# A token mixer with a routed low-rank layer on one Trainium2 core: fewer routing instructions on VectorE, and the scaled low-rank row split into fp16 parts before it is turned

## Chip, cores and metric

One core of one Trainium2 chip. The time is device microseconds of one execution; of several runs the median is given. The span is the time from the first to the last instruction in the profile.

## What is computed

For each of 64 batches of 256 tokens and 1024 channels, all in fp32:

```
k = layernorm(x);  v = ctx
x1 = x + wkv(w, u, k, v)              # a decaying sum over time, channel by channel
z  = layernorm(x1)
logits = z @ gate_w.T                 # 8 experts
top-2 of softmax(logits), renormalised, times 16 -> wmat[token, expert]
h  = z @ A.T                          # 8 experts x 16 ranks = 128 columns
hw = h * wmat (each expert's 16 columns by its weight)
out = x1 + z @ W.T + hw @ B           # 1024 x 1024, and 128 x 1024
```

Here `hw`, 128 tokens by 128 columns, is the scaled low-rank row. The renormalised weights of the two best experts are 1/(1+e) and e/(1+e) with e = exp(second - first).

## The kernel before

A batch has two tiles of 128 tokens (j = 0, 1). The matmuls run on fp16 pairs: each fp32 operand is a high part and the fp16 of the rest, and a product is high x high, high x low and low x high. The kernel is a pipeline over batches, written by hand for each engine: in step s each engine's queue holds work of four batches. Batch s + 1 is normalised for the first time (`first_norm` on ScalarE, called ACT; exp of the keys goes to `e_nat`, then 16 DMAs on SyncE's queue rearrange it, `move_e`). Batch s goes through the recurrence. Batch s - 1 gets its residual and second norm. Batch s - 2 (`ffn` in the code) goes through the projection, the routing and the large matmul. Batch s - 3 is stored. Steps 3 to 62 are a loop with four steps unrolled, so 15 passes and 14 jumps back; the steps before and after are written out.

A step has four quarters, q = 0 to 3, each for two of the eight channel blocks of the recurrence. In a quarter VectorE (DVE) runs two scans (L691) over `ek`, two `with_present` (L699) for `den`, two scans over `ekv`, two `with_present` for `num`, and two 32x32 stream transposes (L672) that bring in `e_t` and `v_t` of the coming quarter. GpSimd (POOL) makes `ek` (L351), `ekv` (L356), one copy (L357) and the quotient `y_t` (L363). ACT takes the reciprocal of `den` as exp of minus log (L445, L447). TensorE (PE) turns y and the normalised x by fp32 transposes (L522, L534), ACT takes x's high part (L451), DVE its low part (L720); DVE also adds the residual (L714) and evacuates the output (L706).

The part of the change is this chain, once per tile j, in the quarters q = 2j and q = 2j + 1:

- PE: `project` (L542 to L544, 24 matmuls) fills `hl_ps`: 128 columns of h and 8 of logits. It waits for the last `low_x`.
- DVE, q = 2j, woven between the recurrence's instructions so that none waits for itself: copy of the logits (L750), top-8 (L757), difference second minus first (L764), index (L766, two instructions), cast of the index (L774), 1 + e (L776), second weight (L778), mix (L785), reciprocal (L788), product `hw` (L790). ACT makes e between them (L470), as soon as the difference is there.
- PE, q = 2j + 1: after the first six of the 24 matmuls of `main` (L558 to L560) comes `turn_hw` (L550), one fp32 transpose of `hw` into PSUM. Then six matmuls, a group of four transposes, six matmuls, four transposes, six matmuls, and `lora` (L565 to L567, two halves of three matmuls).
- ACT, at the start of q = 2j + 1: `hw_hi` (L463) as fp16 from PSUM. In ACT's queue it stands behind the last work of the quarter before, which at q = 1 is the whole `first_norm` of the coming batch's tile 0 (L418 to L424, itself behind two `high_x`) and at q = 3 the `second_norm` of tile 0.
- DVE, q = 2j + 1, between `den` and the scans of `ekv`: `hw_lo` (L725), PSUM minus `hw_hi`.

Each engine executes its queue in order; `wait(engine, semaphore, count)` holds the queue. The order in PE's step is

```python
if ffn.real:
    main(ffn, j, o, range(0, 2))
    if o == 1:
        turn_hw(ffn, j)
for h in range(2):
    if ffn.real:
        main(ffn, j, o, range(2 + 2 * h, 4 + 2 * h))
```

Of the kernel before, what the change touches and what calls it, by code (L numbers as in the profile page):

```python
# [94 lines left out]
def wkv_ffn(nc, x, ctx_in, w, u, W, gate_w, A, B, out):  # L95
# [29 lines left out]
    with ExitStack() as stack:  # L125
# [6 lines left out]
        def sem(name):  # L132
# [21 lines left out]
        hw_hi = sb("hw_hi", [P, P], F16)  # L154
        hw_lo = sb("hw_lo", [P, P], F16)
# [8 lines left out]
        ident = sb("ident", [P, P])  # L164
        wu_row = sb("wu_row", [CH, 2, P])
# [19 lines left out]
        logits = sb("logits", [P, NE])  # L185
# [13 lines left out]
        hwt_ps = hl_ps[:, 2 * AG:2 * AG + P]  # L199
# [14 lines left out]
            x_turned hi_ready lo_ready hl_ready route d_ready e2_ready second_ready mixed  # L214
            hw_ready hwt_turned hwhi_ready hwlo_ready out_summed out_ready""".split()
# [119 lines left out]
        def _(pool):  # L335
# [42 lines left out]
        def _(act):  # L378
            nc.scalar.preload_act_table_set("natural_log_exp_and_others")
            act.wait_ge(S["eps_ready"], 1)  # L380
# [108 lines left out]
        def _(pe):  # L489
# [57 lines left out]
            def turn_hw(b, j):  # L547
                wait(pe, S["hw_ready"], b.count(2, j + 1))
                wait(pe, S["hwlo_ready"], b.count(2, j))
                nc.tensor.transpose(hwt_ps, hw[:, :], ident[:, :]).then_inc(S["hwt_turned"], 1)  # L550
# [11 lines left out]
            def lora(b, j, o):  # L562
                at = slice(o * HALF, o * HALF + HALF)
                wait(pe, S["hwlo_ready"], b.count(2, j + 1))
# [5 lines left out]
            def step(s):  # L570
                ffn = s.ago(2)
                if s.loop is None and s.number == 2:
                    pe.wait_ge(S["set_split"], SETUP)
                for q in range(4):
# [26 lines left out]
        def _(dve):  # L601

            nc.vector.memset(eps[:, :], EPS).then_inc(S["eps_ready"], 1)
            nc.vector.memset(largest[:, :], 0.0).then_inc(S["maxed"], 1)
# [18 lines left out]

            dve.wait_ge(S["maxed"], 1)
# [25 lines left out]
            link(nc.vector.reciprocal(scale[:, :], power[:, :]))  # L650

# [36 lines left out]
            def sums(dst, src, q, done):  # L688

                for c in range(2):  # L690
                    nc.vector.tensor_tensor_scan(out=dst[:, c, 1:T],  # L691
# [4 lines left out]
            def with_present(dst, src, past, q, done):  # L696

                for c in range(2):
                    nc.vector.scalar_tensor_tensor(dst[:, q % 2, c, 1:T], src[:, q % 2, c, 1:T],  # L699
# [27 lines left out]
            ROUTE = 5  # L727

            def step(s):
                ffn = s.ago(2)  # L730
                for q in range(4):
# [4 lines left out]
                    def routed(n):  # L736

                        if route:
                            wait(dve, S["route"], ffn.count(2 * ROUTE, ROUTE * j + n))

# [6 lines left out]
                    if route:  # L747
                        wait(dve, S["hw_ready"], ffn.count(2, j))
                        wait(dve, S["hl_ready"], ffn.count(2, j + 1))
                        nc.vector.tensor_copy(logits[:, :], hl_ps[:, ER:AG]).then_inc(S["route"], 1)  # L750
                    n = s.count(PAIRS, q + 1)
                    routed(1)
                    if s.real:
                        wait(dve, S["ek_ready"], n)
                        sums(q_ps, ek, q, S["q_ready"])
                    if route:
                        nc.vector.max(top[:, :], logits[:, :]).then_inc(S["route"], 1)  # L757
                    if s.real:
                        wait(dve, S["q_ready"], s.count(2 * PAIRS, 2 * (q + 1)))
                        wait(dve, S["y_ready"], s.count(PAIRS, q - 1))  # L760
                        with_present(den, ek, q_ps, q, S["den_ready"])
                    if route:
                        routed(2)
# [8 lines left out]
                    if route:  # L772
                        routed(3)
                        nc.vector.tensor_copy(rt[:, 0:2], top_i[:, 0:2]).then_inc(S["route"], 1)  # L774
                        wait(dve, S["e2_ready"], ffn.count(2, j + 1))
                        nc.vector.tensor_scalar(rt[:, 4:5], rt[:, 3:4], 1.0, None, ALU.add).then_inc(S["route"], 1)  # L776
                        routed(4)
                        nc.vector.tensor_scalar(w_second[:, :], expert_ps, rt[:, 1:2], rt[:, 3:4],  # L778
                                                ALU.is_equal, ALU.mult).then_inc(S["second_ready"], 1)
                    if s.real:  # L780
                        wait(dve, S["p_ready"], s.count(2 * PAIRS, 2 * (q + 1)))
                        with_present(num, ekv, p_ps, q, S["num_ready"])
                    if route:
# [3 lines left out]
                        routed(5)  # L787
                        nc.vector.reciprocal(rt[:, 5:6], rt[:, 4:5]).then_inc(S["mixed"], 1)  # L788
                        wait(dve, S["mixed"], ffn.count(4, 2 * (j + 1)))
# [42 lines left out]
```

## Time and profile before

| | |
|---|---|
| median of 3 runs | 2203.49 us (2203.23 to 2203.9) |
| the profiled execution's own time | 2204.09 us |
| its span | 2202.0 us |
| busy, share of the span | PE 89%, DVE 94%, ACT 69%, POOL 46% |
| mean granted TensorE clock | 0.984 |

Busy time counts an instruction from start to end. Neighbouring DVE instructions overlap at their edges, so what one costs in a full queue is the distance from its start to the next one's start. A matmul's end is modelled, and matmuls are pipelined: a row of 0.38 us can be followed by the next after 0.22 us. "idle before" in brackets is the time in which the engine had nothing running, with the instruction whose end released it; "issue" stands where nothing in the profile released it.

### The profile page before, as it was taken

The numbers are of one execution on the slowest core, as the hardware profiler recorded it, in microseconds if no ns is written. First come the engines' busy times: TensorE is split into PE (matmuls) and PEld (weight loads), VectorE is DVE, ScalarE is ACT, GpSimd is POOL, SyncE is SP. The second block draws the span as 40 slices with busy tenths as digits, with TensorE's granted clock in tenths as the row PEclk, the third lists the DMA queues.
The fourth block names the chain that finished last, engine by engine and source line by source line (L and its number), as shares of the span: only waits on it lengthen the run. The fifth ranks groups of instructions, "written<-read, shape, count | busy, mean of one in ns | idle before, by whom it ended". The sixth has DMA issues, their size and how long they took to land.

```text
span 2202.0 us, 43294 instructions
## 1 busy us (share of the span) xinstructions
PE 1959.2 (89%) x12250; PEld 1129.4 (51%) x12250; DVE 2070.8 (94%) x5174; ACT 1525.0 (69%) x3097; POOL 1006.4 (46%) x1032
## 2 busy tenths in 40 slices
PE   2299999999999999999999999999999999999999
PEld 1255555555555555555555555555555555555555
DVE  5899999999999999999999999999999999999993
ACT  4667777777677677677677677777777677777752
POOL 1544444544444444444444444444444454444440
PEclk8599999999999999999999999999999999999999
DMA  7435445445445444444544544534544544444510
GB/s 191 115 86 145 116 125 143 120 123 140 127 118 138 131 117 135 133 116 134 140 119 127 143 114 128 148 110 127 146 116 124 144 115 125 143 117 125 141 58 39
DMA packets 198231, 275.42 MB, mean 125 GB/s; under 512 B 33048, under 2 KB 164120, under 8 KB 198048
## 3 DMA queue, kind: packets, MB, share of 16 engines
q1 hardware_dynamic: 198048, 273.82, 45.2%
q14 instruction: 170, 1.39, 0.2%
q8 instruction: 13, 0.21, 0.0%
HBM read 139.50 MB, written 67.11 MB: 94 GB/s over the span
## 4 chain that ended last, share of the span: by engine, by line
DVE 47%; PE 26%; issue 15%; ACT 7%; POOL 3%; SPq 1%; DVEq 1%; DMA 0%; POOLq 0%; ACTq 0%
DVE p_ps L691 8%; DVE q_ps L691 7%; PE out_ps L558 7%; PE out_ps L559 7%; PE out_ps L560 7%; DVE den L699 5%; DVE e_t L672 5%; DVE v_t L672 4%; DVE num L699 4%; DVE xb L714 4%; DVE x_parts L720 3%; POOL y_t L363 3%; DVE xb L706 2%; PE yx_ps L534 2%; PE yx_ps L522 2%
## 5 line engine op out<-in xcount | busy, mean ns | idle before, releaser
L558 PE MATMUL out_ps<-w_hi,x_parts 128*128 128x512 f16 x2048 | 777.2, 380 | 48.7 <-DVE xb L706 47.7
L559 PE MATMUL out_ps<-w_lo,x_parts 128*128 128x512 f16 x2048 | 776.4, 379 | 0.0
L560 PE MATMUL out_ps<-w_hi,x_parts 128*128 128x512 f16 x2048 | 776.3, 379 | 0.0
L351 POOL TENSOR_TENSOR ek<-e_t,grow 128x512 f32<-128x512 f32 x256 | 326.4, 1275 | 899.7 <-DVE e_t L672 899.7
L363 POOL TENSOR_TENSOR y_t<-num,den 128x510 f32<-128x510 f32 x256 | 325.3, 1271 | 188.3 <-ACT den L447 188.2
L691 DVE TENSOR_TENSOR_SCAN q_ps<-own_ps,ek 128x255 f32<-128x255 f32 x512 | 325.4, 681 | 17.1 <-POOL ek L351 2.4
L356 POOL TENSOR_TENSOR ekv<-ek,v_t 128x512 f32<-128x512 f32 x256 | 326.4, 1275 | 22.2 <-POOL ek L351 3.3
L560 PEld LDWEIGHTS out_ps<-w_hi,x_parts 128*128 128x128 f16 x2048 | 200.4, 98 | 241.9 <-issue 0.3
L691 DVE TENSOR_TENSOR_SCAN p_ps<-own_ps,ekv 128x255 f32<-128x255 f32 x512 | 322.7, 676 | 0.0
L558 PEld LDWEIGHTS out_ps<-w_hi,x_parts 128*128 128x128 f16 x2048 | 200.3, 98 | 223.8 <-DVE xb L706 62.3
L542 PE MATMUL hl_ps<-ag,x_parts 128*128 128x136 f16 x1024 | 189.2, 224 | 112.3 <-DVE x_parts L720 112.3
L559 PEld LDWEIGHTS out_ps<-w_lo,x_parts 128*128 128x128 f16 x2048 | 200.5, 98 | 159.0 <-issue 0.2
L451 ACT ACTIVATE x_parts<-yx_ps 128x512 f16<-128x512 f32 x256 | 152.6, 596 | 173.9 <-PE yx_ps L534 169.1
L470 ACT ACTIVATE rt<-rt,power 128x1 f32<-128x1 f32 x128 | 37.8, 296 | 313.9 <-DVE rt L764 313.9
L699 DVE SCALAR_TENSOR_TENSOR den<-ek,rho,q_ps 128x255 f32<-128x255 f32 x512 | 223.0, 478 | 5.5
L699 DVE SCALAR_TENSOR_TENSOR num<-ekv,rho,p_ps 128x255 f32<-128x255 f32 x512 | 221.7, 475 | 4.7
L706 DVE SCALAR_TENSOR_TENSOR xb<-out_ps,sc,xb 128x512 f32<-128x512 f32 x256 | 177.1, 732 | 24.4 <-issue 14.7
L544 PE MATMUL hl_ps<-ag,x_parts 128*128 128x136 f16 x1024 | 188.6, 223 | 0.0
L543 PE MATMUL hl_ps<-ag,x_parts 128*128 128x136 f16 x1024 | 188.6, 223 | 0.0
L672 DVE STREAM_TRANSPOSE e_t<-e_quad 128x512 f32<-128x512 f32 x256 | 180.3, 704 | 8.1 <-DMA e_quad<-e_nat 8.1
L445 ACT ACTIVATE den<-den 128x510 f32<-128x510 f32 x256 | 157.9, 617 | 35.4 <-issue 31.6
L542 PEld LDWEIGHTS hl_ps<-ag,x_parts 128*128 128x128 f16 x1024 | 100.4, 98 | 150.7 <-DVE x_parts L720 103.2
(117 smaller groups left out, 3412.2 us busy)
## 6 DMA issues: line engine op xcount, KB each, us to landing
xb<-in_x_dram SPq DMA_DIRECT2D x128, 512.0 KB, 5.1
ctx_sb<-in_ctx_dram SPq DMA_DIRECT2D x256, 256.0 KB, 5.2
e_quad<-e_nat SPq DMA_DIRECT2D x1024, 64.0 KB, 2.0
out_dram<-xb SPq DMA_DIRECT2D x128, 512.0 KB, 2.9
xb<-in_L_ffn_W_dram SPq DMA_DIRECT2D x1, 2048.0 KB, 9.7
xn<-in_L_ffn_W_dram SPq DMA_DIRECT2D x1, 1024.0 KB, 5.7
x_parts<-in_L_ffn_W_dram SPq DMA_DIRECT2D x1, 1024.0 KB, 8.9
y_t<-in_L_ffn_A_dram SPq DMA_DIRECT2D x1, 512.0 KB
```

The lines of the kernel that those rows point to most:

```text
L351: nc.gpsimd.tensor_tensor(ek[:, i], e_t[:, i], grow[:, 2 * q:2 * q + 2, :], ALU.mult).then_inc(S["ek_ready"], 1)
L356: nc.gpsimd.tensor_tensor(ekv[:, i], ek[:, i], v_t[:, i], ALU.mult).then_inc(S["ekv_ready"], 1)
L363: nc.gpsimd.tensor_tensor(y_t[:, b.slot(2), 2 * q:2 * q + 2, 1:T], num[:, q % 2, :, 1:T], den[:, q % 2, :, 1:T], ALU.mult).then_inc(S["y_r ...
L542: nc.tensor.matmul(hl_ps[:, 0:AG], x_hi[:, j, k, :], ag_hi[:, k, :], start=(k == 0), stop=False)
L543: nc.tensor.matmul(hl_ps[:, 0:AG], x_hi[:, j, k, :], ag_lo[:, k, :], start=False, stop=False)
L558: nc.tensor.matmul(out_ps[o][:, :], x_hi[:, j, k, :], w_hi[:, k, at], start=(k == 0), stop=False)
L559: nc.tensor.matmul(out_ps[o][:, :], x_hi[:, j, k, :], w_lo[:, k, at], start=False, stop=False)
L560: nc.tensor.matmul(out_ps[o][:, :], x_lo[:, j, k, :], w_hi[:, k, at], start=False, stop=False)
L672: nc.vector.transpose(dst[:, q % 2].rearrange("p c (g i) -> p c g i", i=Q), src[:, b.slot(2), :, 2 * q * Q:2 * q * Q + 2 * Q].rearrange("p ...
L691: nc.vector.tensor_tensor_scan(out=dst[:, c, 1:T], data0=decay_ps[:, 2 * q + c:2 * q + c + 1].to_broadcast([P, T - 1]), data1=src[:, q % 2 ...
L699: nc.vector.scalar_tensor_tensor(dst[:, q % 2, c, 1:T], src[:, q % 2, c, 1:T], rho[:, 2 * q + c:2 * q + c + 1], past[:, c, 1:T], ALU.mult, ...
L706: nc.vector.scalar_tensor_tensor(at, out_ps[o][:, :], sc[:, 2:3], at, ALU.mult, ALU.add).then_inc(S["out_ready"], 1)
```

## The change

The chain has the same results in another order. The copy of the logits goes; top-8 and index read PSUM. ACT makes the exponent itself: top-1 times minus the scale, then exp of second times scale plus that, then log(1 + e) and exp of minus that, which replaces DVE's difference, its 1 + e and its reciprocal. Some waits move between the two halves of a pair of scans or `with_present`, and the second weight between the two halves of `num`. The row `hw` is split where it lies: ACT writes the fp16 high part (SBUF to SBUF), POOL the low part, then PE turns both as fp16 blocks, and ACT copies both from PSUM in one instruction. PE's turn moves behind the second six matmuls of `main`. The cast of the identity to fp16, a vector of ones and minus the gate's scale are made once at the start. The core of the diff:

```diff
-        hwt_ps = hl_ps[:, 2 * AG:2 * AG + P]
+        hwt_ps = hl_ps[:, 2 * AG:2 * AG + P].bitcast(F16).rearrange("p (m t) -> p m t", m=2)
...
 # POOL
+            def low_hw(b, j):
+                wait(pool, S["hwhigh_ready"], b.count(2, j + 1))
+                nc.gpsimd.tensor_tensor(hw_parts[:, 1, :], hw[:, :], hw_parts[:, 0, :], ALU.subtract).then_inc(S["hwlow_ready"], 1)
...
                 for q in range(PAIRS):
+                    if q % 2 and s.ago(2).real:
+                        low_hw(s.ago(2), q // 2)
                     last = (s, q - 1) if q else (s.ago(1), PAIRS - 1)
                     if last[0].real:
                         quotient(*last)
...
 # ACT
+            def weigh(b, j):
+                n = b.count(2, j + 1)
+                wait(act, S["top_ready"], n)
+                nc.scalar.activation(rt[:, 2:3], top[:, 0:1], ACT.Copy, scale=less_power[:, 0:1]).then_inc(S["top_scaled"], 1)
+                wait(act, S["top_scaled"], n)
+                nc.scalar.activation(rt[:, 3:4], top[:, 1:2], ACT.Exp, scale=power[:, 2:3],
+                                     bias=rt[:, 2:3]).then_inc(S["e2_ready"], 1)
+                wait(act, S["e2_ready"], n)
+                nc.scalar.activation(rt[:, 4:5], rt[:, 3:4], ACT.Ln, bias=one[:, 0:1]).then_inc(S["log_sum"], 1)
+                wait(act, S["log_sum"], n)
+                nc.scalar.activation(rt[:, 5:6], rt[:, 4:5], ACT.Exp, scale=-1.0).then_inc(S["first_ready"], 1)
...
                     if q % 2 and ffn.real:
-                        wait(act, S["hwt_turned"], ffn.count(2, j + 1))
-                        wait(act, S["out_summed"], ffn.count(4, 2 * j))
-                        nc.scalar.activation(hw_hi[:, :], hwt_ps, ACT.Copy).then_inc(S["hwhi_ready"], 1)
+                        wait(act, S["hw_ready"], ffn.count(2, j + 1))
+                        wait(act, S["hwt_turned"], ffn.count(2, j))
+                        nc.scalar.activation(hw_parts[:, 0, :], hw[:, :], ACT.Copy).then_inc(S["hwhigh_ready"], 1)
                     last = (s, q - 1) if q else (s.ago(1), PAIRS - 1)
                     if last[0].real:
                         reciprocal(*last)
+                    if q % 2 and ffn.real:
+                        wait(act, S["hwt_turned"], ffn.count(2, j + 1))
+                        wait(act, S["out_summed"], ffn.count(4, 2 * j))
+                        nc.scalar.activation(hwt_parts[:, :, :], hwt_ps, ACT.Copy).then_inc(S["hwt_ready"], 1)
                     if ffn.real and q % 2 == 0:
-                        wait(act, S["d_ready"], ffn.count(2, j + 1))
-                        nc.scalar.activation(rt[:, 3:4], rt[:, 2:3], ACT.Exp,
-                                             scale=power[:, 2:3]).then_inc(S["e2_ready"], 1)
+                        weigh(ffn, j)
...
 # PE
             def turn_hw(b, j):
-                wait(pe, S["hw_ready"], b.count(2, j + 1))
-                wait(pe, S["hwlo_ready"], b.count(2, j))
-                nc.tensor.transpose(hwt_ps, hw[:, :], ident[:, :]).then_inc(S["hwt_turned"], 1)
+                wait(pe, S["hwlow_ready"], b.count(2, j + 1))
+                wait(pe, S["hwt_ready"], b.count(2, j))
+                nc.tensor.transpose(hwt_ps[:, 0], hw_parts[:, 0, :], ident_half[:, :])
+                nc.tensor.transpose(hwt_ps[:, 1], hw_parts[:, 1, :], ident_half[:, :]).then_inc(S["hwt_turned"], 1)
...
                         main(ffn, j, o, range(0, 2))
-                        if o == 1:
-                            turn_hw(ffn, j)
                     for h in range(2):
                         if ffn.real:
                             main(ffn, j, o, range(2 + 2 * h, 4 + 2 * h))
+                            if o == 1 and h == 0:
+                                turn_hw(ffn, j)
...
 # DVE
-            def low_hw(b, j):
-                wait(dve, S["hwhi_ready"], b.count(2, j + 1))
-                nc.vector.tensor_tensor(hw_lo[:, :], hwt_ps, hw_hi[:, :], ALU.subtract).then_inc(S["hwlo_ready"], 1)
...
-                        nc.vector.tensor_copy(logits[:, :], hl_ps[:, ER:AG]).then_inc(S["route"], 1)
...
-                        sums(q_ps, ek, q, S["q_ready"])
+                        sums(q_ps, ek, q, S["q_ready"], logits_there)
...
-                        nc.vector.max(top[:, :], logits[:, :]).then_inc(S["route"], 1)
+                        nc.vector.max(top[:, :], hl_ps[:, ER:AG]).then_inc(S["top_ready"], 1)
...
-                        with_present(den, ek, q_ps, q, S["den_ready"])
+                        with_present(den, ek, q_ps, q, S["den_ready"], top_there)
...
-                        nc.vector.tensor_scalar(rt[:, 2:3], top[:, 1:2], top[:, 0:1], None,
-                                                ALU.subtract).then_inc(S["d_ready"], 1)
-                        nc.vector.max_index(top_i[:, :], top[:, :], logits[:, :]).then_inc(S["route"], 1)
+                        nc.vector.max_index(top_i[:, :], top[:, :], hl_ps[:, ER:AG]).then_inc(S["index_ready"], 1)
-                    if o == 1 and ffn.real:
-                        low_hw(ffn, j)
...
-                        nc.vector.tensor_scalar(rt[:, 4:5], rt[:, 3:4], 1.0, None, ALU.add).then_inc(S["route"], 1)
...
-                        with_present(num, ekv, p_ps, q, S["num_ready"])
+                        with_present(num, ekv, p_ps, q, S["num_ready"], second_weight)
...
-                        nc.vector.reciprocal(rt[:, 5:6], rt[:, 4:5]).then_inc(S["mixed"], 1)
-                        wait(dve, S["mixed"], ffn.count(4, 2 * (j + 1)))
+                        wait(dve, S["mixed"], ffn.count(2, j + 1))
+                        wait(dve, S["first_ready"], ffn.count(2, j + 1))
```

The functions put between two halves (`logits_there`, `top_there`) only wait, for `hl_ready` and `top_ready`; `second_weight` waits for the cast and for e and then makes L778's product.

## Rows read from the trace of the kernel before

**Rows 1.** The page, busy time of each engine (share of the span) and instructions.
```profile
PE 1959.2 (89%) x12250; PEld 1129.4 (51%) x12250; DVE 2070.8 (94%) x5174; ACT 1525.0 (69%) x3097; POOL 1006.4 (46%) x1032
```
**Rows 2.** Timeline of PE, one step: start, duration, line, operation, out<-in [idle before <-releaser].
```profile
994.88 0.23 PE L542 MATMUL hl_ps<-ag,x_parts 128*128 128x136 f16 x1 [1.73 <-DVE x_parts L720]
...
1005.06 0.60 PE L522 MATMUL yx_ps<-ident,y_t 128*128 128x128 f32 x4
...
1009.82 0.22 PE L542 MATMUL hl_ps<-ag,x_parts 128*128 128x136 f16 x1
...
1012.07 0.39 PE L558 MATMUL out_ps<-w_hi,x_parts 128*128 128x512 f16 x1 [0.67 <-DVE xb L706]
...
1027.48 0.23 PE L542 MATMUL hl_ps<-ag,x_parts 128*128 128x136 f16 x1 [1.73 <-DVE x_parts L720]
```
**Rows 3.** Timeline of DVE: the routed quarter q = 2, q = 3, the next logits.
```profile
1012.59 0.15 DVE L750 COPY logits<-hl_ps 128x8 f32<-128x8 f32 x1
1012.87 1.27 DVE L691 TENSOR_TENSOR_SCAN q_ps<-own_ps,ek 128x255 f32<-128x255 f32 x2
1014.05 0.15 DVE L757 MAX8 top<-logits 128x8 f32<-128x8 f32 x1
...
1014.96 0.21 DVE L764 TENSOR_SCALAR rt<-top 128x1 f32<-128x1 f32 x1
1015.09 0.08 DVE L766 MATCH_VALUE_LOAD top_i<-top,logits 128x8 f32 x1
...
1015.23 1.25 DVE L691 TENSOR_TENSOR_SCAN p_ps<-own_ps,ekv 128x255 f32<-128x255 f32 x2
...
1016.79 0.86 DVE L699 SCALAR_TENSOR_TENSOR num<-ekv,rho,p_ps 128x255 f32<-128x255 f32 x2
1017.57 0.22 DVE L785 SCALAR_TENSOR_TENSOR mix<-own_ps,rt,w_second 128x8 f32<-128x8 f32 x1
...
1017.89 0.35 DVE L790 SCALAR_TENSOR_TENSOR hw<-hl_ps,rt,mix 128x128 f32<-128x128 f32 x1
1018.16 0.70 DVE L672 STREAM_TRANSPOSE e_t<-e_quad 128x512 f32<-128x512 f32 x1
...
1022.67 0.29 DVE L725 TENSOR_TENSOR hw_lo<-hl_ps,hw_hi 128x128 f16<-128x128 f32 x1
1022.87 1.26 DVE L691 TENSOR_TENSOR_SCAN p_ps<-own_ps,ekv 128x255 f32<-128x255 f32 x2
...
1029.11 0.17 DVE L750 COPY logits<-hl_ps 128x8 f32<-128x8 f32 x1 [0.37 <-PE hl_ps L544]
```
**Rows 4.** Waits between 100 and 2100 us: us in total, times, longest.
```profile
ACT rt L470 <- DVE rt L764: 288.2, 122, 5.3
...
ACT den L445 <- issue: 31.6, 14, 2.5
...
DVE xb L706 <- issue: 14.7, 14, 1.1
```
**Rows 5.** Timeline of ACT: the second high part of x, hw_hi, the reciprocal.
```profile
1001.27 0.60 ACT L451 ACTIVATE x_parts<-yx_ps 128x512 f16<-128x512 f32 x1 [1.14 <-PE yx_ps L534]
...
1006.24 0.26 ACT L463 ACTIVATE hw_hi<-hl_ps 128x128 f16<-128x128 f32 x1
...
1007.05 0.63 ACT L447 ACTIVATE den<-den 128x510 f32<-128x510 f32 x1
```
**Rows 6.** Timeline of POOL in the same stretch.
```profile
1002.87 1.27 POOL L351 TENSOR_TENSOR ek<-e_t,grow 128x512 f32<-128x512 f32 x1 [5.47 <-DVE e_t L672]
...
1005.43 0.19 POOL L357 COPY y_t<-v_t 128x2 f32<-128x2 f32 x1
1007.83 1.28 POOL L363 TENSOR_TENSOR y_t<-num,den 128x510 f32<-128x510 f32 x1 [2.20 <-ACT den L447]
```
**Rows 7.** Timeline of PE: the starts of a step with the loop's jump, and the next.
```profile
272.96 0.23 PE L542 MATMUL hl_ps<-ag,x_parts 128*128 128x136 f16 x1 [1.80 <-DVE x_parts L720]
...
306.35 0.23 PE L542 MATMUL hl_ps<-ag,x_parts 128*128 128x136 f16 x1 [1.73 <-DVE x_parts L720]
```

More of the change, by code:

```diff
@@ L153, in wkv_ffn @@
         x_hi, x_lo = x_parts[:, 0], x_parts[:, 1]
-        hw_hi = sb("hw_hi", [P, P], F16)
-        hw_lo = sb("hw_lo", [P, P], F16)
+        hw_parts = sb("hw_parts", [P, 2, ER], F16)
+        hwt_parts = sb("hwt_parts", [P, 2, P], F16)
+        hw_hi, hw_lo = hwt_parts[:, 0], hwt_parts[:, 1]
         w_hi = sb("w_hi", [P, CH, O], F16)
@@ L184, in wkv_ffn @@
         junk2 = sb("junk2", [P, 2])
-        logits = sb("logits", [P, NE])
+        less_power = sb("less_power", [P, 1])
+        one = sb("one", [P, 1])
         mix = sb("mix", [P, NE])
@@ L213, in wkv_ffn @@
             den_ready num_ready log_ready r_ready y_first y_ready y_turned x1_ready ln2_step xn_ready
-            x_turned hi_ready lo_ready hl_ready route d_ready e2_ready second_ready mixed
-            hw_ready hwt_turned hwhi_ready hwlo_ready out_summed out_ready""".split()
+            x_turned hi_ready lo_ready hl_ready top_ready index_ready number_ready top_scaled e2_ready log_sum first_ready second_ready mixed
+            hw_ready hwhigh_ready hwlow_ready hwt_turned hwt_ready half_ident out_summed out_ready""".split()
         S = {n: sem(n) for n in names}
@@ L547, in turn_hw @@
             def turn_hw(b, j):
[L548 to L550 removed]
+                wait(pe, S["hwlow_ready"], b.count(2, j + 1))
+                wait(pe, S["hwt_ready"], b.count(2, j))
+                nc.tensor.transpose(hwt_ps[:, 0], hw_parts[:, 0, :], ident_half[:, :])
+                nc.tensor.transpose(hwt_ps[:, 1], hw_parts[:, 1, :], ident_half[:, :]).then_inc(S["hwt_turned"], 1)
             def main(b, j, o, ks):
@@ L563, in lora @@
                 at = slice(o * HALF, o * HALF + HALF)
-                wait(pe, S["hwlo_ready"], b.count(2, j + 1))
+                wait(pe, S["hwt_ready"], b.count(2, j + 1))
                 nc.tensor.matmul(out_ps[o][:, :], hw_hi[:, :], b_hi[:, at], start=False, stop=False)
@@ L603, in _ @@
             nc.vector.memset(eps[:, :], EPS).then_inc(S["eps_ready"], 1)
+            nc.vector.memset(one[:, :], 1.0).then_inc(S["eps_ready"], 1)
             nc.vector.memset(largest[:, :], 0.0).then_inc(S["maxed"], 1)
@@ L650, in _ @@
             link(nc.vector.reciprocal(scale[:, :], power[:, :]))
+            link(nc.vector.tensor_scalar(less_power[:, :], power[:, 2:3], -1.0, None, ALU.mult))
             link(nc.vector.tensor_tensor(sc[:, 3:4], scale[:, 1:2], scale[:, 3:4], ALU.mult))
@@ L686, in turn_in, with sums @@
                 turn(v_t, ctx_sb, b, q, S["v_turned"])
-            def sums(dst, src, q, done):
+            def sums(dst, src, q, done, between=None):
                 for c in range(2):
+                    if c == 1 and between:
+                        between()
                     nc.vector.tensor_tensor_scan(out=dst[:, c, 1:T],
@@ L694, in sums, with with_present @@
                                                  initial=0.0, op0=ALU.mult, op1=ALU.add).then_inc(done, 1)
-            def with_present(dst, src, past, q, done):
+            def with_present(dst, src, past, q, done, between=None):
                 for c in range(2):
+                    if c == 1 and between:
+                        between()
                     nc.vector.scalar_tensor_tensor(dst[:, q % 2, c, 1:T], src[:, q % 2, c, 1:T],
@@ L734, in step, with logits_there, top_there, second_weight @@
                     low_weights(s, q)
-                    def routed(n):
+                    def logits_there():
                         if route:
-                            wait(dve, S["route"], ffn.count(2 * ROUTE, ROUTE * j + n))
+                            wait(dve, S["hl_ready"], ffn.count(2, j + 1))
+                    def top_there():
+                        if route:
+                            wait(dve, S["top_ready"], ffn.count(2, j + 1))
+                    def second_weight():
+                        if route:
+                            wait(dve, S["number_ready"], ffn.count(2, j + 1))
+                            wait(dve, S["e2_ready"], ffn.count(2, j + 1))
+                            nc.vector.tensor_scalar(w_second[:, :], expert_ps, rt[:, 1:2], rt[:, 3:4],
+                                                    ALU.is_equal, ALU.mult).then_inc(S["second_ready"], 1)
                     if q == 0 and s.ago(3).real:
@@ L747, in step @@
                     if route:
-                        wait(dve, S["hw_ready"], ffn.count(2, j))
-                        wait(dve, S["hl_ready"], ffn.count(2, j + 1))
-                        nc.vector.tensor_copy(logits[:, :], hl_ps[:, ER:AG]).then_inc(S["route"], 1)
+                        wait(dve, S["hwlow_ready"], ffn.count(2, j))
                     n = s.count(PAIRS, q + 1)
-                    routed(1)
                     if s.real:
                         wait(dve, S["ek_ready"], n)
-                        sums(q_ps, ek, q, S["q_ready"])
+                        sums(q_ps, ek, q, S["q_ready"], logits_there)
+                    else:
+                        logits_there()
                     if route:
-                        nc.vector.max(top[:, :], logits[:, :]).then_inc(S["route"], 1)
+                        nc.vector.max(top[:, :], hl_ps[:, ER:AG]).then_inc(S["top_ready"], 1)
                     if s.real:
@@ L772, in step @@
                     if route:
-                        routed(3)
-                        nc.vector.tensor_copy(rt[:, 0:2], top_i[:, 0:2]).then_inc(S["route"], 1)
-                        wait(dve, S["e2_ready"], ffn.count(2, j + 1))
-                        nc.vector.tensor_scalar(rt[:, 4:5], rt[:, 3:4], 1.0, None, ALU.add).then_inc(S["route"], 1)
-                        routed(4)
-                        nc.vector.tensor_scalar(w_second[:, :], expert_ps, rt[:, 1:2], rt[:, 3:4],
-                                                ALU.is_equal, ALU.mult).then_inc(S["second_ready"], 1)
+                        wait(dve, S["index_ready"], ffn.count(2, j + 1))
+                        nc.vector.tensor_copy(rt[:, 0:2], top_i[:, 0:2]).then_inc(S["number_ready"], 1)
                     if s.real:
                         wait(dve, S["p_ready"], s.count(2 * PAIRS, 2 * (q + 1)))
-                        with_present(num, ekv, p_ps, q, S["num_ready"])
+                        with_present(num, ekv, p_ps, q, S["num_ready"], second_weight)
+                    else:
+                        second_weight()
                     if route:
```

11 lines of the change are left out of this document (7 added, 4 removed).

## Prediction

> **What bounds the kernel now.** I read the page's busy times first: VectorE (DVE) is busy for 94% of the span, TensorE (PE) for 89% [rows 1]. Both are close enough to full that one step has to be laid out in time. In the timeline I took the step that starts when PE begins the projection L542, released by DVE's last split L720, at 994.88; the next one starts at 1027.48, so a step lasts 32.60 us [rows 2]. All times below are counted from 994.88. Inside the step DVE runs one instruction behind another [rows 3]; its one wait is 0.37 us before the copy of the logits at 1029.11. PE waits for DVE twice, 1.73 us at L542 and 0.67 us at L558 [rows 2]. So DVE sets the step and PE has 2.40 us to spare. ScalarE (ACT) and GpSimd (POOL) have idle time; ACT for one waits 288.2 us in all for the score difference L764 [rows 4].
>
> **What DVE loses.** In a routed quarter (q = 0 and 2) the starts in [rows 3] give: the copy L750 goes, 0.28 us (12.59 to 12.87). L764 goes, 0.13 (14.96 to 15.09). L776 goes and the cast L774 slips under the end of the second scans: from those scans to the numerator it was 1.56 (15.23 to 16.79); now the scans need 1.26 and about 0.04 for their signal, and the second weight L778 goes between the halves of the numerator at about 0.20, as the equally short L725 costs (22.67 to 22.87). That is 1.50, a saving of 0.06. The reciprocal L788 goes: from the mix to the product it was 0.32 (17.57 to 17.89); the product must now wait for the mix, 0.22 and about 0.03, a saving of 0.07. Sum 0.54 per routed quarter. In the quarters after them (q = 1 and 3) the subtraction L725 leaves DVE: 0.20 each. At q = 0 the wait of 0.37 is covered too, since the first scan now runs ahead of it. Together 1.9 us of 32.6 in a step.
>
> **What ACT gains.** Three more small activations per routed quarter (copy, log, second exponential), about 0.3 each. The chain starts at the top-8 (14.05) instead of the difference (14.96), so it ends about when the one exponential did. This lies in the wait of [rows 4]; if that cover went, 0.9 us would come onto ACT ahead of the high parts of x. I cost it at nothing. The copy of the turned parts, 128x256, is put after the reciprocal of the denominators; it moves the next batch's normalisation by some 0.3 us and its 16 moves of e with it, which I take as still ahead of DVE's need. At q = 3 ACT's new wait for the turned parts stands ahead of high_x, whose transposes come on PE right behind that turn, so nothing is lost there.
>
> **What PE meets.** This is the term that decides. Before, PE turned the fp32 row as soon as DVE had it, and ACT's copy came behind. Now PE's turn needs ACT's high part and then POOL's low part, and PE runs in order: behind it stand turn_y, main, lora and the next projection. ACT's copy stands, as L463 did, behind the first normalisation of the next batch, which itself follows the second high_x; that one waits 1.14 us for PE's transposes at 1001.27 [rows 5]. So L463's place, 1006.24, is +11.36 from the step's start and is set by PE, not by DVE: a faster DVE does not pull it forward. From there: copy 0.26 [rows 5]; ACT to POOL 0.15 (the reciprocal ends at 1007.68, POOL starts at 1007.83) [rows 5, 6]; the subtraction of 128x128 on POOL, which no row shows. Its bounds are 0.32, a quarter of the 1.27 of ek's 512 columns, and 1.27 itself; on the line between the 128x2 copy (0.19) and ek it is 0.19 + 126 x 1.08/510 = 0.46 [rows 6]. I take 0.46, as the fixed part must be paid. POOL to PE nothing to 0.15; I take 0.05, as a matmul is already queued. PE may go on at 11.36 + 0.26 + 0.15 + 0.46 + 0.05 = 12.28. In the new order it arrives six matmuls later than before, where turn_y started (1005.06, +10.18), less 0.1 for the old transpose: +10.08. **PE stalls 2.2 us in q = 1 of every step**, nearly all that it has to spare. At q = 3 POOL is the late one (it does ek and ekv first), but it ends about as PE arrives: no term.
>
> The row on which a rule bears is DVE's own subtraction, 0.28 us for 128x128 [rows 3], against the 0.46 above. The Trainium skill, page "GPSIMD Engine Reference", section "Engine selection", speaks against this move: two-input elementwise work belongs on VectorE, GpSimd being about twice as slow. By its factor the subtraction would be an estimated 0.57 instead of 0.46, the step 0.11 longer and the whole 7 us longer than my sum.
>
> **The new step.** The two fp16 transposes: nothing to 0.39 (L558's 512 columns) [rows 2]; I take 0.1, a pair of 128 columns being a quarter and less. turn_y then starts at +12.38. From turn_y to the next projection PE needs 4.76 (1005.06 to 1009.82), and DVE sees the logits 1.63 after a projection begins (1027.48 to 1029.11) [rows 2, 3]: +18.77. There DVE, which has waited at the second turned y before (its saving of q = 0 and 1 ends in that wait), holds at the second scan. From that scan to the top-8 is half of the pair, 0.59; from top-8 to the next e_t it was 4.11 (14.05 to 18.16), less 0.13, 0.06 and 0.07 is 3.85: +23.21. From there to the next step's start was 9.32 (1018.16 to 1027.48), less 0.20: **+32.33**. The step shrinks by 0.27 us, not by 1.9. It holds for the 61 steps that have both a finishing batch and a coming one: 16.5 us.
>
> **The loop's jump.** Four steps are unrolled. A step with the jump lasts 33.39 (272.96 to 306.35) [rows 7], 0.79 more. DVE waits 14.7/14 = 1.05 us there and ACT 31.6/14 = 2.26 [rows 4]. PE's own jump hides in its wait of 1.80 [rows 7]; now PE arrives with no time to spare. Bounds: nothing, and 1.80. I take 1.3, between DVE's price and the upper bound. Against the old 0.79 that is 0.5 lost, 14 times: 7.1 us. Set-up gains one link of DVE's chain, two small fills and a cast, under 0.5 us; the last batches run on PE alone and keep their time.
>
> Sum: -16.5 + 7.1 + 0.3 = -9.1. Against the profiled run's 2204.09 that is 2195.0; that run was 0.6 above the median of 2203.49, so 2194 to 2195. I say **2195**.
>
> **The rivals.** (A) Slower: POOL's subtraction is dear, through fp16 operands or its start. Every 0.1 us in it goes straight into PE's stall, 6.1 us in all. My gain is gone at 0.61, slower by more than 0.2% it is from 0.68 on. At 0.9 the time is 2222; with ek's full 1.27 it is 2244. For it: no row shows this instruction; against it: both simple scalings stay below. (B) No change: a PE jump at its bound (7 us more) or the subtraction at twice DVE's: 2202. (C) The jump costs PE nothing more: the extra of 0.79 vanishes as well, and the time is 2204.1 - 16.5 - 11.1 = 2177. Against it stand DVE's 1.05 and ACT's 2.26. The Trainium skill, page "Advanced Engine Details and Errata", section "Control Flow Timing", gives a plain branch about 51 ns, which speaks for (C); the waits of DVE and ACT at the jump do not agree with so little. (D) The whole DVE saving comes through, 1.9 x 61 = 116 us: 2088. PE could do it without its waits (32.6 - 2.4 = 30.2), but only if ACT's copy came before the normalisation, and its order says otherwise.
>
> **How the numbers follow.** Forecast 0.52, A 0.16, B 0.17, C 0.10, D 0.05. A measurement of this kernel can tell 0.2% (4.4 us) from no change. Faster by more than that are C, D and nine tenths of the forecast's case: 0.61; within it B and the rest of the forecast's: 0.23; slower A: 0.16. The range takes in C with 5 us of its own uncertainty below, 2172, and A up to a subtraction of 0.75, 2213; D and dear A lie outside.
>
> **What would show it.** Right: PE waits some 2.2 us for POOL before the fp16 transposes at q = 1 and next to nothing at q = 3; its wait for DVE at L542 and L558 all but vanishes; DVE's share falls and it waits for PE at turned y and at the logits; steps of 32.3, and 33.6 at a jump. Wrong: POOL's subtraction far from 0.46, no PE wait there, or ACT's copy starting well before +11.3.

## The result, and the profile after

The changed kernel takes 2277.78 us (median of 4 runs, 2272.52 to 2287.09), the kernel before beside it 2203.36 (4 runs, 2202.51 to 2203.9): ratio 1.0343, 95% interval 1.0305 to 1.0381. Ratios here and below are of fast runs against runs of before taken beside them, so they differ a little from the quotients of the medians shown, and one of the ten runs of e1_turn_later, 2213.95 us, was slow and is not in its ratio. It is slower by 3.4%, where 2195 was forecast; the range ended at 2213. The profiled execution of after took 2281.62 us, with a span of 2279.8 and a mean granted TensorE clock of 0.951, against 0.984 before.

The page of after, its busy times, to be set against [rows 1]:

```profile
PE 2051.6 (90%) x12378; PEld 1149.8 (50%) x12378; DVE 2013.0 (88%) x4537; ACT 1674.0 (73%) x3609; POOL 1057.0 (46%) x1160
```

DVE lost 58 us of work, as a shorter routing should. PE gained 92 us of busy time, and its new instructions cannot account for that: the groups of instructions by line and shape give all 128 matmuls of a fp16 block 29 us, and a fp32 transpose went for each pair. The other work of PE became longer.

```profile
L575 PE MATMUL hl_ps<-ident_half,hw_parts 128*128 128x128 f16 x128 | 29.3, 229 | 121.2 <-POOL hw_parts L372 121.2
L372 POOL TENSOR_TENSOR hw_parts<-hw,hw_parts 128x128 f16<-128x128 f32 x128 | 54.7, 427 | 154.2 <-ACT hw_parts L486 154.2
```

The waits of PE, and under them the longest of DVE's, between 100 and 2150 us (total, times, longest):

```profile
PE hl_ps L575 <- POOL hw_parts L372: 119.0, 60, 2.0
PE hl_ps L567 <- DVE x_parts L755: 10.0, 11, 5.2
...
DVE xb L749 <- PE yx_ps L547: 139.0, 108, 2.7
```

So far all is as forecast: PE stands 1.98 us in front of the turn once a step, its old waits for DVE [rows 2] are nearly gone, and DVE now waits for PE at the turned y. A sum of such waits would have left the step at about 32.3 us. The timeline of PE, one step from projection to projection, shows what came on top:

```profile
996.83 0.23 PE L567 MATMUL hl_ps<-ag,x_parts 128*128 128x136 f16 x1
...
1006.69 0.38 PE L586 MATMUL out_ps<-w_hi,x_parts 128*128 128x512 f16 x1
1009.05 0.23 PE L575 MATMUL hl_ps<-ident_half,hw_parts 128*128 128x128 f16 x1 [1.99 <-POOL hw_parts L372]
...
1009.93 0.38 PE L585 MATMUL out_ps<-w_lo,x_parts 128*128 128x512 f16 x1
1010.15 0.57 PE L586 MATMUL out_ps<-w_hi,x_parts 128*128 128x512 f16 x1
1010.51 0.63 PE L584 MATMUL out_ps<-w_hi,x_parts 128*128 128x512 f16 x1
1010.94 0.63 PE L585 MATMUL out_ps<-w_lo,x_parts 128*128 128x512 f16 x1
...
1013.50 0.44 PE L586 MATMUL out_ps<-w_hi,x_parts 128*128 128x512 f16 x1
1013.78 0.38 PE L584 MATMUL out_ps<-w_hi,x_parts 128*128 128x512 f16 x1
...
1030.93 0.23 PE L567 MATMUL hl_ps<-ag,x_parts 128*128 128x136 f16 x1
```

Read the distances between starts: 0.22 us up to 1010.15, then 0.43 until 1013.50, then 0.22 again. From 1010.15 to 1013.50 the same matmul takes twice its time, and the step lasts 34.10 us. The windows of the same step name the cause (length, busy time of PE, PEld, DVE, ACT and POOL, granted clock, DMA share, GB/s):

```profile
1006.70:1009.00 2.30, 0.37 (x2) 0.00 (x0) 2.23 (x5) 2.25 (x4) 0.43 (x1) 1.00 0.29 112
1009.00:1012.70 3.70, 3.65 (x17) 2.27 (x18) 1.39 (x4) 3.57 (x9) 1.27 (x1) 0.66 0.00 0
1012.70:1016.00 3.30, 3.30 (x18) 1.56 (x17) 2.64 (x6) 2.79 (x5) 1.63 (x2) 0.86 0.08 20
1016.00:1030.00 14.00, 14.00 (x92) 8.03 (x89) 13.84 (x34) 8.54 (x21) 7.37 (x9) 1.00 0.47 134
```

The granted clock is 1.00 during the wait and falls behind it: means of 0.66 and 0.86 in windows that hold both levels, 1.2 and 2.4 GHz. The Trainium skill, page "TensorE: Matmul & The Clock Gate", section "What's actually happening", says that PE's clock is gated to one of two levels by how busy PE has lately been; the trace agrees as far as it shows the fall behind a gap.

Not every step pays. In one stretch four steps in a row kept the clock with the same wait in front of the same turn; the timeline of PE, one of them:

```profile
1271.26 0.23 PE L567 MATMUL hl_ps<-ag,x_parts 128*128 128x136 f16 x1 [0.38 <-DVE x_parts L755]
...
1283.48 0.23 PE L575 MATMUL hl_ps<-ident_half,hw_parts 128*128 128x128 f16 x1 [1.99 <-POOL hw_parts L372]
...
1284.80 0.38 PE L584 MATMUL out_ps<-w_hi,x_parts 128*128 128x512 f16 x1
1285.01 0.38 PE L585 MATMUL out_ps<-w_lo,x_parts 128*128 128x512 f16 x1
...
1303.68 0.23 PE L567 MATMUL hl_ps<-ag,x_parts 128*128 128x136 f16 x1
```

That step lasts 32.42 us (1271.26 to 1303.68). So this one trace holds both prices, and the difference, 34.10 - 32.42 = 1.68 us, is the clock's. Of the 61 steps, counted by successive matmuls of `main` that start 0.38 to 0.5 us apart, 46 ran in part at half clock: 46 x 1.68 = 77 us. By the granted clock each of these 46 stretches begins 0.0 to 1.2 us behind the turn's wait.

### The profile page after: what moved, and what is told of

It is laid out like the page before. It is cut to its first block, busy times and chain, and to the rows that moved or that the text cites. A ratio compares the mean times of both kernels' runs of the same rounds, so it can differ in the third digit from the quotient of the medians.

```text
span 2279.8 us, 43452 instructions
## 1 busy us (share of the span) xinstructions
PE 2051.6 (90%) x12378; PEld 1149.8 (50%) x12378; DVE 2013.0 (88%) x4537; ACT 1674.0 (73%) x3609; POOL 1057.0 (46%) x1160
## 4 chain that ended last, share of the span: by engine, by line
PE 46%; issue 25%; DVE 13%; POOL 7%; ACT 7%; SPq 1%; POOLq 0%; DVEq 0%; DMA 0%; ACTq 0%
PE out_ps L585 10%; PE out_ps L584 10%; PE out_ps L586 10%; PE yx_ps L547 5%; DVE p_ps L724 3%; POOL ekv L359 3%; PE yx_ps L559 2%; POOL ek L354 2%; DVE den L734 2%; DVE q_ps L724 2%; PE hl_ps L569 1%; PE hl_ps L567 1%; PE hl_ps L568 1%; DVE e_t L703 1%; ACT den L457 1%
## 5 line engine op out<-in xcount | busy, mean ns | idle before, releaser
L584 PE MATMUL out_ps<-w_hi,x_parts 128*128 128x512 f16 x2048 | 800.2, 391 | 6.4 <-DVE xb L741 6.3
L585 PE MATMUL out_ps<-w_lo,x_parts 128*128 128x512 f16 x2048 | 800.1, 391 | 0.0
L586 PE MATMUL out_ps<-w_hi,x_parts 128*128 128x512 f16 x2048 | 799.5, 390 | 0.0
L724 DVE TENSOR_TENSOR_SCAN q_ps<-own_ps,ek 128x255 f32<-128x255 f32 x512 | 331.5, 682 | 8.2 <-PE hl_ps L569 2.5
L586 PEld LDWEIGHTS out_ps<-w_hi,x_parts 128*128 128x128 f16 x2048 | 205.4, 100 | 256.5 <-issue 26.0
L749 DVE SCALAR_TENSOR_TENSOR xb<-yx_ps,xb 128x512 f32<-128x512 f32 x256 | 169.7, 680 | 148.2 <-PE yx_ps L547 147.9
L584 PEld LDWEIGHTS out_ps<-w_hi,x_parts 128*128 128x128 f16 x2048 | 205.4, 100 | 182.2 <-issue 14.4
L585 PEld LDWEIGHTS out_ps<-w_lo,x_parts 128*128 128x128 f16 x2048 | 205.4, 100 | 182.1 <-issue 13.4
L734 DVE SCALAR_TENSOR_TENSOR num<-ekv,rho,p_ps 128x255 f32<-128x255 f32 x512 | 233.0, 477 | 4.6
L547 PE MATMUL yx_ps<-ident,y_t 128*128 128x128 f32 x1024 | 178.6, 304 | 17.1 <-POOL y_t L366 9.5
L547 PEld LDWEIGHTS yx_ps<-ident,y_t 128*128 128x128 f32 x1024 | 141.8, 158 | 72.2 <-issue 30.1
```

The lines of the kernel that those rows point to most:

```text
L547: mm = nc.tensor.transpose(to, y_t[:, b.slot(2), HC * h + c, j * P:j * P + P], ident[:, :])
L584: nc.tensor.matmul(out_ps[o][:, :], x_hi[:, j, k, :], w_hi[:, k, at], start=(k == 0), stop=False)
L585: nc.tensor.matmul(out_ps[o][:, :], x_hi[:, j, k, :], w_lo[:, k, at], start=False, stop=False)
L586: nc.tensor.matmul(out_ps[o][:, :], x_lo[:, j, k, :], w_hi[:, k, at], start=False, stop=False)
L724: nc.vector.tensor_tensor_scan(out=dst[:, c, 1:T], data0=decay_ps[:, 2 * q + c:2 * q + c + 1].to_broadcast([P, T - 1]), data1=src[:, q % 2 ...
```

## The experiments

The theory: the wait in front of the turn costs TensorE its clock, and that is what makes the kernel slower. The rivals: something in the new split is dear by itself (the fp16 turn, POOL's subtraction, the PSUM block that both share), or the wait costs its length and no more. Steps below are measured from one tile-0 projection to the next; "plain" is the usual step that kept its clock and lies away from the loop's jump. The last two columns are of the profiled execution alone. The first step of every kernel begins at half clock from the set-up, which is the 1 of before and of e6; the count of e4 leaves that step out.

| kernel | median us (runs) | ratio to before, 95% | plain step | half clock, steps of 61 |
|---|---|---|---|---|
| before | 2203.36 (4) | 1 | 32.60 | 1 |
| after | 2277.78 (4) | 1.0343 [1.0305, 1.0381] | 32.42 | 46 |
| e10_fill_a_part | 2216.6 (8) | 1.0056 [1.0033, 1.008] | 32.42 | 2 |
| e5_fill_with_fewer | 2246.34 (4) | 1.0206 [1.017, 1.0243] | 32.42 | 5 |
| e3_fill_the_wait | 2274.71 (5) | 1.0321 [1.0303, 1.0338] | 32.42 | 12 |
| e1_turn_later | 2190.14 (10) | 0.9924 [0.9892, 0.9956] | 31.76 | 5 |
| e2_high_part_earlier | 2173.82 (4) | 0.9847 [0.9825, 0.987] | 31.8 | 7 |
| e8_both_moves | 2173.46 (4) | 0.9846 [0.9805, 0.9886] | 31.8 | 6 |
| e4_before_with_a_wait | 2349.92 (4) | 1.0662 [1.0644, 1.0679] | 34.35 | 22 (of 60) |
| e6_routing_only | 2159.43 (4) | 0.9803 [0.9787, 0.982] | 32.04 | 1 |
| e7_split_only | 2298.79 (4) | 1.0438 [1.0417, 1.0458] | 33.54 | 15 |
| e9_routing_and_early_turn | 2144.5 (4) | 0.9736 [0.9719, 0.9752] | 31.5 | 2 |

**Fill the wait with useless work.** If the clock is the cost, PE need not wait less, only be busy. The first trial puts 32 fp16 matmuls, in tile 0 alone, into columns of `hl_ps` that nothing reads (they lie between the logits and the block of the turn):

```diff
                             if o == 1 and h == 0:
+                                if j == 0:
+                                    wait(pe, S["hw_ready"], ffn.count(2, 1))
+                                    wait(pe, S["hwt_ready"], ffn.count(2, 0))
+                                    for _ in range(32):
+                                        nc.tensor.matmul(hl_ps[:, AG:AG + P], ident_half[:, :], ident_half[:, :], start=True, stop=True)
                                 turn_hw(ffn, j)
```

> The changed kernel with 32 useless matmuls of 128 columns (1.8 us of PE work) put in front of the turn at q = 1, where PE waits; their result is read by nobody. Theory 1, clock part: PE stays busy, the rest of the wait is some 0.3 us, the clock stays near 0.98, and the step is that of the few steps of the changed kernel that kept the clock, 32.42 us: 2190 to 2205 us, 75 us faster with more work. Theory 1b (only the wait costs, the clock is a companion): 2270 to 2280 us. Theory 2: 2260 to 2280 us or more.

It took 2274.71, so the expected time was missed; by the time alone the rivals' 2260 to 2280 fit, and only the steps tell them apart (the profiled execution took 2258.0). The steps away from the jump did what the theory says: 32.42 us at full clock. The loss sits at the jump, where the waits of PE between 100 and 2150 us show a new row:

```profile
PE hl_ps L569 <- issue: 34.9, 14, 3.1
...
PE hl_ps L575 <- POOL hw_parts L372: 12.0, 61, 0.2
```

The wait for POOL is down to 0.2 each, but 14 times PE waits some 2.5 us in the middle of the projection for nothing that the profile shows; those steps last 35 to 38 us. With 16 fp32 transposes in place of the 32 matmuls the same:

```diff
+                                    for _ in range(16):
+                                        nc.tensor.transpose(hl_ps[:, AG:AG + P], ident[:, :], ident[:, :])
```

> As the run with 32 useless matmuls, but the wait at q = 1 is filled by 16 useless fp32 transposes of the identity (0.11 us each, 1.8 us): half as many instructions for the same busy time. There the steps away from the jump were 32.42 us without half-clock matmuls, and the jump's steps 36 to 38 us with PE waiting for nothing that the profile shows. Clock theory, and the jump's loss from the longer instruction stream: 32.42 us again away from the jump, jump steps shorter than there, 2195 to 2240 us. If useless work itself costs: 2260 us or more.

2246.34, a little above what was expected; plain steps of 32.42 again, and a smaller loss at the jump (17 waits of 1.8 us in the mean). So the filling must be short. Four of the same transposes, 0.44 us of work, shorten the wait only to 1.55:

```diff
-                                    for _ in range(16):
+                                    for _ in range(4):
```

> The changed kernel with four useless fp32 transposes (0.44 us) in PE's wait at q = 1, so that about 1.55 us of it are left, less than the 1.73 us that PE waited in each step of the kernel before at full clock. If the length of the one wait decides on the clock: it is kept in most steps, 32.4 us a step, 2200 to 2225 us. If it does not: half-clock matmuls in three of four steps as in the changed kernel, 2265 to 2285 us.

2216.6, as expected. The waits of PE (100 to 2150 us):

```profile
PE hl_ps L575 <- POOL hw_parts L372: 94.3, 61, 1.6
...
PE out_ps L586 <- issue: 12.6, 11, 1.6
```

The turn starts at the same +12.22 as in after, all of the split is in place, and its result arrives no earlier; PE has only done 0.44 us of useless work. The kernel is 61 us faster than after, with 2 steps at half clock instead of 46: the first one, and one in which the clock falls behind a wait of 2.33 us at the jump. Behind the turn it never falls. The window from the turn on in one step, to be set against 1009.00:1012.70 of after with its 0.66:

```profile
985.95:989.65 3.70, 3.70 (x23) 2.25 (x24) 2.44 (x7) 3.60 (x8) 1.28 (x1) 1.00 0.02 4
```

Neither a dear fp16 turn nor a plain delay can do that. This run decides between the theory and its rivals.

**Take the wait away.** Two ways: the turn of tile 0 behind the last six matmuls of `main`, or ACT's high part of tile 0 ahead of the next batch's normalisation.

```diff
-                            if o == 1 and h == 0:
+                            if o == 1 and h == 1 - j:
                                 turn_hw(ffn, j)
```

> The changed kernel with one line moved: in the quarter q = 1 PE's turn of the two fp16 parts stands six matmuls and one group of transposes later (1.7 us), so PE arrives about when POOL is done. Theory 1 (the loss is PE's wait of 2.0 us for POOL at that turn, and PE's halved clock in the 3.4 us of matmuls after it): the wait falls under 0.5 us, the granted clock stays near 0.98, and the step is set by DVE or by the 16 moves of e, 31 to 32.2 us: 2120 to 2180 us in all. Theory 2 (the two-byte transposes into PSUM, or the routing's new waits, slow PE or DVE down): clock 0.95 and 2260 to 2280 us stay.

```diff
                         high_x(ffn, 1, 1)
+                        high_hw(ffn, 0)
...
-                    if q % 2 and ffn.real:
-                        wait(act, S["hw_ready"], ffn.count(2, j + 1))
-                        wait(act, S["hwt_turned"], ffn.count(2, j))
-                        nc.scalar.activation(hw_parts[:, 0, :], hw[:, :], ACT.Copy).then_inc(S["hwhigh_ready"], 1)
+                    if q == 3 and ffn.real:
+                        high_hw(ffn, 1)
```

> The changed kernel with ACT's high part of tile 0 put ahead of the first normalisation of the coming batch (at the end of q = 0) instead of behind it. Theory 1: ACT does it at about +7 instead of +11.4, POOL after ekv at about +10, PE waits at most 0.3 us for it; the clock stays near 0.98 and the step is 31 to 32.2 us: 2120 to 2180 us. Theory 2 (two-byte transposes or routing): 2260 to 2280 us.

Then both edits in one kernel:

> The changed kernel with both mends: ACT's high part of tile 0 ahead of the first normalisation, and PE's turn for that tile six matmuls and one group of transposes later. Theory: PE has no wait for POOL at q = 1 at all; the step is still 31.76 us, since DVE waits for the moves of e in either mend (70 us in all); 2160 to 2180 us. If the rest of PE's wait was what held either mend: 2120 to 2150 us.

The three took 2190.14, 2173.82 and 2173.46; the first is a little above its expectation. The fp16 turn and POOL's subtraction run in all of them, at 0.984, 0.981 and 0.983 of the full clock, so they are not dear by themselves. Both moves together gain no more than the second alone. Another wait has come up, as the waits of DVE in e8_both_moves show (100 to 2050 us):

```profile
DVE e_t L707 <- DMA e_quad<-e_nat: 73.1, 59, 3.1
```

The moves of e on SyncE's queue now arrive too late for DVE, 1.24 us a step; in e1 and e2 the same wait adds up to 70.7 and 72.8 us. That they set the step in these three is read from the waits, as no run sped them up.

**Put a wait into the kernel before.** No instruction of the change, only a wait of PE at q = 1 for the reciprocal of `den`, behind the second six matmuls of `main`:

```diff
                             main(ffn, j, o, range(2 + 2 * h, 4 + 2 * h))
+                            if q == 1 and h == 0 and s.real:
+                                wait(pe, S["r_ready"], s.count(PAIRS, 1))
```

> The kernel before, with nothing of the change in it but a wait: at q = 1, after the second six matmuls, PE waits for ACT's reciprocal of the denominators of this quarter 0 (it ends at about +12.7; PE arrives at +10.2), 2.5 us. Theory 1: the wait alone gives PE a late start of the next projection, 33.2 us a step, and with the halved clock 1.7 us more, about 34.8: 2320 to 2350 us and a clock near 0.95. Theory 1b (no part of the clock): 2235 to 2245 us. Theory 2 (the change's own instructions): 2203 us.

2349.92, in the expected range. The waits of PE (100 to 2250 us), and a window right behind one of them:

```profile
PE yx_ps L522 <- ACT den L447: 165.7, 61, 2.8
PE hl_ps L542 <- DVE x_parts L722: 92.5, 61, 5.2
```

```profile
1001.38:1005.00 3.62, 3.62 (x12) 1.99 (x13) 1.86 (x5) 3.46 (x8) 1.02 (x1) 0.54 0.00 0
```

A bare wait brings the clock down too, but here it is the smaller part: 22 steps at half clock, each about 1.7 us longer, make some 37 us of the 146 lost. The rest is the wait's length: the plain step is 34.35, more than I had worked out, because PE goes on 13.03 us after its projection and everything behind that follows (13.03 + 4.76 to the next projection, 1.63 to the logits, 5.57 and 9.32 through DVE's chain, 34.3). That a wait of 2.7 us lost the clock less often than one of 2.0 means that the wait's length alone does not decide it.

**The two halves of the change apart.** e6_routing_only has the new routing and the old split; its core against after is

```diff
-                nc.tensor.transpose(hwt_ps[:, 0], hw_parts[:, 0, :], ident_half[:, :])
-                nc.tensor.transpose(hwt_ps[:, 1], hw_parts[:, 1, :], ident_half[:, :]).then_inc(S["hwt_turned"], 1)
+                nc.tensor.transpose(hwt_ps, hw[:, :], ident[:, :]).then_inc(S["hwt_turned"], 1)
...
-                nc.gpsimd.tensor_tensor(hw_parts[:, 1, :], hw[:, :], hw_parts[:, 0, :], ALU.subtract).then_inc(S["hwlow_ready"], 1)
...
+                nc.vector.tensor_tensor(hw_lo[:, :], hwt_ps, hw_hi[:, :], ALU.subtract).then_inc(S["hwlo_ready"], 1)
...
-                            if o == 1 and h == 0:
-                                turn_hw(ffn, j)
```

with the turn and ACT's copy back in their old places. e7_split_only has the old routing and the new split; its core against before is the same lines with the signs turned.

> The new routing alone; turn, high part and low part of the scaled row as in the kernel before (fp32 turn after the first six matmuls, ACT's copy from PSUM, DVE's subtraction). The theory that the wait at the turn is the whole loss: DVE's step is 32.60 less 0.37 less 2 x 0.54 = 31.15 us, but the moves of e, which set 31.76 us in the two runs without the wait, are 0.3 us earlier here: 31.2 to 31.5 us a step, 2130 to 2165 us in all. The rival that the routing's split pairs and its ACT chain cost as much as they save: 2200 us or more.

> The new split and turn alone; routing as in the kernel before. Theory: PE's wait at the turn as in the changed kernel, 2.0 us; the copy of the logits then waits for PE at q = 2, and by the rows the step is 12.33 + 4.76 + 1.63 + 5.57 + 9.12 = 33.4 us with the full clock; with 1.7 us of half clock in three of four steps 2310 to 2335 us. Without any part of the clock 2250 us. If the split were harmless: 2185 to 2195 us (0.20 off DVE twice a step).

The routing alone is 2.0% faster, the split alone 4.4% slower. The time of e6 lies within its range, but half of what was expected of its step did not come: 32.04 us and not 31.2 to 31.5. The waits of DVE (100 to 2150 us):

```profile
DVE hw_lo L747 <- ACT hw_hi L478: 57.4, 64, 4.9
```

DVE's saving now ends in a wait for ACT's `hw_hi`, 0.8 us a step, which still stands behind the next batch's normalisation. e7 landed just under its range: its plain step was near the 33.4 expected, but 15 steps and not three of four lost the clock. So most of what the split alone costs is not the clock but the longer step that its waits make at full clock: without the routing's saving the plain step grows from 32.60 to 33.54, some 57 us in 61 steps, and 15 stretches at half clock add some 25. In after the saving pays for that (32.42 against 32.60), and what remains is nearly all the clock's.

**A version that beats both.** e6_routing_only with that copy mended: for tile 0, PE's fp32 turn right behind the second `turn_x` of q = 0, and ACT's copy right behind the second `high_x`, ahead of the normalisation.

```diff
                         main(ffn, j, o, range(0, 2))
-                        if o == 1:
-                            turn_hw(ffn, j)
+                        if q == 3:
+                            turn_hw(ffn, 1)
...
                             turn_x(ffn, 1, h)
+                            if h == 1:
+                                turn_hw(ffn, 0)
...
                         high_x(ffn, 1, 1)
+                        high_hw(ffn, 0)
```

> The new routing with the old split, and for tile 0 PE's fp32 turn right behind the second group of x's transposes in q = 0 and ACT's high part ahead of the first normalisation. In the run with the routing alone DVE waited 0.78 us a step for that high part, and the step was 32.04 us. Theory: that wait goes, the step falls to what the moves of e allow, 31.76 us as in the runs without the wait: 2138 to 2160 us. If ACT's place was not what held the routing: 2155 to 2165 us as before.

2144.5 us, 2.6% faster than before and 5.9% faster than after (2144.5 / 2277.78 = 0.941), within the range expected, with a step of 31.5 us (31.76 was expected) at a clock of 0.985. What DVE waits for there (100 to 2100 us):

```profile
DVE e_t L696 <- DMA e_quad<-e_nat: 25.9, 61, 1.6
DVE xb L734 <- issue: 10.2, 14, 0.8
```

## Why the prediction was wrong, point by point

**The step that failed** is the one called the term that decides: "PE stalls 2.2 us in q = 1 of every step, nearly all that it has to spare". The stall was placed and sized right (1.98 us, up to +12.22, forecast +12.28) and priced wrong: as a delay at full clock. The two old waits, 1.73 and 0.67 us a step [rows 2], had left the clock at 1.00 from the second step on, as the window of before below shows (clock 1.00, third from the end; the mean of 0.984 comes from the set-up and the end), and I took 2.2 us for no worse. No rival had the clock in it; A, the one on the slow side, put its loss on POOL's subtraction.

```profile
142.30:2170.00 2027.70, 1874.32 (x11777) 1075.21 (x11778) 1950.18 (x4918) 1437.77 (x2933) 957.65 (x976) 1.00 0.45 126
```

**What was right in size.** POOL's subtraction took 0.427 us, forecast 0.46. DVE's own took 0.29 [rows 3], where the prediction read 0.28; the ratio is 1.5. The Trainium skill, page "GPSIMD Engine Reference", section "Engine selection", puts two-input elementwise work on GpSimd at about twice VectorE's time; here the measurement decides for 1.5. ACT's copy started at +11.37, forecast +11.36; a timeline of ACT and one of POOL in the step shown above:

```profile
1008.20 0.29 ACT L486 ACTIVATE hw_parts<-hw 128x128 f16<-128x128 f32 x1
```

```profile
1008.57 0.43 POOL L372 TENSOR_TENSOR hw_parts<-hw,hw_parts 128x128 f16<-128x128 f32 x1 [2.00 <-ACT hw_parts L486]
```

At q = 3 PE did not wait. The step that kept its clock was 32.42 us, forecast 32.33. The jump cost 1.66 us in the mean, forecast 1.3 (14 pairs of steps on either side of a jump, each step less 32.42, or less 34.10 at half clock; they range from 1.16 to 2.36).

**The sum mended.** 2195.0 + 61 x 0.09 (the step) + 14 x 0.36 (the jump) + 46 x 1.68 (the clock) = 2195.0 + 5.5 + 5.0 + 77.3 = 2282.8, against 2281.6 of the profiled execution. The clock's term is most of the miss.

**The rivals.** A's direction came true and its mechanism did not: at 0.427 the subtraction is below what A needed. B and C left the clock out as the forecast did. D said that the DVE saving comes through only if ACT's copy moves ahead of the normalisation. e2 and e9 made that move: it gave 0.6 us a step over the plain step of after and 0.5 over e6, until the moves of e came due.

**What stays open** is why the clock falls in one step and not in the next. Waits of 1.98 us lost it in 46 steps of after and in 15 of e7, which has a second wait of 0.94 us at q = 3; four steps in a row of after kept it with the same wait; behind 1.55 in e10 it was never lost, behind the 2.7 to 2.8 of e4 in 22 steps. The jump bears on it, but not one way: of the 15 steps of after that kept the clock 12 hold the loop's jump, and so do 12 of the 22 of e4 that lost it. That speaks for the place of the wait in time, and is not shown: where the wait falls in time, and what PE does between waits, were not varied by themselves. Also open is why the half-clock steps of e7 are so much fewer, so that the halves of the change don't add up: -44 and +95 us apart, +74 together.

## What to carry to other kernels

A wait put into TensorE's queue has two prices: its length, which may fit into the slack of the step, and what the clock does behind it, which comes on top; look at the granted clock and at the distances of equal matmuls right behind the wait. Before a piece of work goes into an in-order queue, follow its operands back to the queue place of their first producer (here one copy behind a whole normalisation), and move that first. Two changes that come in one diff are worth measuring apart: here one half was worth 2% and the other cost more than that.

## What the runs showed of the hardware

- At half clock successive 128x512 fp16 matmuls start 0.43 us apart and at full clock 0.22, with the fall a little behind the wait and not at its start. 0.44 us of useless transposes inside a wait of 2.0 us brought the steps with such a stretch from 46 to 2 of 61, neither of the two behind that wait.
- The loop's jump cost more, the more useless instructions PE's loop held. Over the plain step, summed from the means by place in the four unrolled steps, e10's jump cost 2.7 us, the 16 transposes of e5 made it 3.6 and the 32 matmuls of e3 4.8 (e3 and e5 with some half-clock steps among them), against 1.66 in after. The number of instructions is not the whole of it: before, e6 and e9 hold the same 12250 matmuls, and their jumps cost about 0.8, 0.2 and 1 us. In e3 the wait stands in the middle of the first projection. What PE waits for there the profile does not show.
- Once the DVE chain is short, its longest wait is for the rearrangement of e by 16 DMAs of 64 KB: 26 us in e9, 73 in e8.
